# Folding a block's running maximum over its key tiles by two in-place maxima instead of one strided reduce

## The chip, the core and the metric

The kernel runs on one core of a Trainium2 chip. The time is the device time of one execution in microseconds (us). A core has five engines that run side by side, each with its own instruction queue: TensorE (PE), VectorE (DVE), ScalarE (ACT), GpSimd (POOL) and SyncE (SP). They are ordered among each other by semaphores only: an instruction adds to one when it is done, and another engine's queue waits until it has reached a value.

## The reference, cut to what matters

One attention layer with an unusual score function, times a gate that a mixture of experts makes; 4096 tokens of 256 features.

```python
xn = _layernorm(x)
q, k, v = xn @ Wq.T + bq, xn @ Wk.T + bk, xn @ Wv.T + bv
qk = q @ k.T                                   # 4096 x 4096
theta = 0.5 + 0.2 * sigmoid(qk) + 0.15 * tanh(qk) + 0.1 * relu(qk)
attn = softmax(theta, axis=-1)
s = (attn @ v) @ Wo.T + bo
g = silu(sum over the top 2 of 8 experts of gate * (xn @ We.T + be))
out = x + s * g
```

The softmax is made stable by subtracting a row's maximum. Since theta grows with qk, and its other terms are bounded, the kernel takes the maximum of relu(qk) over the keys, one value for each query.

## The kernel before, in words

The first 190 us or so hold the layer norm, the projections and the routing, and then the experts' products, together with the scores of the first block. The attention loop follows. Queries are taken in 16 blocks (`j`) of 256. For one block the 4096 keys are passed in 8 steps (`c`, `CPB` = 8) of four key tiles of 128 (`KPC` = 4), so that a step's scores are a tile of 128 keys (partitions) by 4 by 256 queries, 128x1024 in the profile. Steps are numbered through: `s` = 8 j + c, 128 in all (`NS`). The loop from L1138 on (and its like on every engine) begins with step 8 (`EARLY`).

In each step:

- PE makes the scores of step s (`score`, L747, 24 matmuls) and then the products of the probabilities of step s - 12 with the values (`weigh`, L1123 to L1125, 24 matmuls). Before `score(s)` it waits for `b_done`, theta of step s - 2, since the two score tiles in PSUM alternate.
- ACT takes tanh of half the scores (L753), later tanh of the scores (L757), and of step s - 10 the exponential (L1191) and the rounding to the high part (`p_hi`, L1196).
- DVE takes the running maximum (L766, or L763 in a block's first step, into `zmax`, 128x1024), adds the relu term (L770), and later adds the tanh term (`theta`, L775, which releases `b_done`).
- POOL subtracts the row maximum from step s - 9 (L1307, `ring<-ring,top_z`) and takes the low part of the probabilities of step s - 10 (L1315, `p_lo<-ring,p_hi`). In the last four steps of each block it issues a gather of the experts' results too (L1299).

In the last step of a block (c = 7) `zmax` holds a maximum for each key position, key tile and query. DVE folds its four key tiles into one (L1276, `zfold`, 128x256) between the relu term and theta, and counts `folded`. In the next step PE waits for that, between `score` and `weigh`, and transposes `zfold` (`maxima`, L1131 to L1135, into `ps_m`). DVE reduces along the rows (L1264, `row_max`), PE spreads the result by two more transposes (L1155), ACT copies it to `top_z` (L1170), and POOL subtracts it. In the last 8 steps of the kernel DVE takes over POOL's two subtractions (L1247, L1254; `low_last` from two steps sooner).

The first block is handled in the part before the loop. It folds by two maxima already (L987, L989), with the semaphore `fold_step` between them. The order of work on each engine is the order of the lines in the loop's body; it is written by hand.

Of the kernel before, what the change touches and what calls it, by code (L numbers as in the profile page):

```python
# [9 lines left out]
ALU = mybir.AluOpType  # L10
ACT = mybir.ActivationFunctionType
AX = mybir.AxisListType
# [46 lines left out]
def after(engine, semaphore, count):  # L59
    if count > 0:  # L60
        engine.wait_ge(semaphore, count)
# [27 lines left out]
def build(nc, x, wq, wk, wv, wo_t, small, gate_0, expert_rows, expert_0, bo, out):  # L89
# [6 lines left out]
    with ctx:  # L96
        def sb(name, shape, dt=F32, where=ctx, side="left"):
            return where.enter_context(nc.sbuf_tensor(name, shape, dt, side=side))
# [155 lines left out]
        with nc.Block() as block:  # L254

            with ExitStack() as ph:
# [30 lines left out]
                @block.sync  # L287
                def _(sp):
                    load_x(sp, 0)
                    sp.dma_start(wv_sb[:], rows(wv)).then_inc(v_in, 16)  # L290
                    sp.dma_start(wo_sb[:], rows(wo_t)).then_inc(o_in, 16)
                    load_x(sp, 1)
                    load_x(sp, 2)
                    sp.dma_start(wq_sb[:], rows(wq)).then_inc(qk_in, 16)
                    sp.dma_start(wk_sb[:], rows(wk)).then_inc(qk_in, 16)
                    sp.dma_start(ew0[:], expert_0.partition_broadcast(P)).then_inc(ew0_in, 16)
                    for k in (1, 0):
                        sp.dma_start(ew[:, k, :], expert_rows[k * P:(k + 1) * P, :]).then_inc(ew_in[k], 16)
# [401 lines left out]
            zmax = sb("zmax", [P, KPC, GW], F32, att)  # L700
# [10 lines left out]
            folded, zt_ready, max_done, top_ready, top_done = map(sem, ("folded", "zt_ready", "max_done", "top_ready", "top_done"))  # L711
            d_done, exp_done, fold_step = map(sem, ("d_done", "exp_done", "fold_step"))
# [46 lines left out]
            def running_max(dve, s):  # L759
                dve.wait_ge(th_done, s + 1)  # L760
                if s % CPB == 0:
                    after(dve, d_done, s if s == CPB else 0)
                    nc.vector.tensor_scalar(zmax[:], chunk_ps(s), 0.0, None, ALU.max).then_inc(c_done, 1)  # L763
                else:
                    dve.wait_ge(c_done, s)
                    nc.vector.scalar_tensor_tensor(zmax[:], chunk_ps(s), 0.0, zmax[:], ALU.max, ALU.max).then_inc(c_done, 1)  # L766
# [238 lines left out]
            with ExitStack() as ph:  # L1005
# [5 lines left out]
                zfold = sb("zfold", [P, GW], F32, ph)  # L1011
# [46 lines left out]
                def tiles_at(step, s):  # L1058
                    return [(j, q) for j in range(NB) for q in range(GT) if step(j, q) == s]
# [8 lines left out]
                def gate_parts(i):  # L1068
                    return (yg[:, i % GT, 0], yg[:, i % GT, 0]) if late(i) else (ps_w[:, 0], ps_w[:, 1])
# [137 lines left out]
                @block.vector  # L1207
                def _(dve):
                    def mix(i):
                        dve.wait_ge(y1_done, i + 1)  # L1210
                        g = yg[:, i % GT, 1]
                        nc.vector.scalar_tensor_tensor(g, g, weight[:, i, 1:2], gate_parts(i)[0], ALU.mult, ALU.add).then_inc(mix_done, 1)

                    def gate(i):
                        dve.wait_ge(tanh_done, i + 1)
                        g = yg[:, i % GT, 1]
                        nc.vector.scalar_tensor_tensor(g, gate_parts(i)[1], 1.0, g, ALU.add, ALU.mult).then_inc(g_done, 1)

                    def outputs(j):
                        dve.wait_ge(pv_done, CPB * (j + 1))  # L1220
                        nc.vector.reciprocal(rinv[:], ps_o[:, :, D:D + 1]).then_inc(rinv_done, 1)
                        dve.wait_ge(rinv_done, j + 1)
                        dve.wait_ge(g_done, GT * (j + 1))
                        for q in range(GT):
                            nc.vector.scalar_tensor_tensor(ps_o[:, q, 0:D], ps_o[:, q, 0:D], rinv[:, q], yg[:, q, 1],
                                                           ALU.mult, ALU.mult).then_inc(gated, 1)
                        for q in range(GT):
                            dve.wait_ge(gated, GT * j + q + 1)
                            dve.wait_ge(x_loaded[q], 16 * (j + 1))
                            nc.vector.tensor_tensor(x_in3[:, q], ps_o[:, q, 0:D], x_in3[:, q], ALU.add).then_inc(att_done, 1)  # L1230

                    def last_outputs():
                        dve.wait_ge(g_done, NT)
                        for q in range(GT):
                            dve.wait_ge(q_done, q + 1)
                            nc.vector.reciprocal(rinv[:, q], last_o[:, q, D:D + 1]).then_inc(rinv_done, 1)
                            dve.wait_ge(rinv_done, NB - 1 + q + 1)
                            nc.vector.scalar_tensor_tensor(last_o[:, q, 0:D], last_o[:, q, 0:D], rinv[:, q], yg[:, q, 1],
                                                           ALU.mult, ALU.mult).then_inc(gated, 1)
                            dve.wait_ge(gated, GT * (NB - 1) + q + 1)  # L1240
                            dve.wait_ge(x_loaded[q], 16 * NB)
                            nc.vector.tensor_tensor(x_in3[:, q], last_o[:, q, 0:D], x_in3[:, q], ALU.add).then_inc(att_done, 1)

                    def shift_last(d):
                        dve.wait_ge(top_done, NB)
                        dve.wait_ge(b_done, d + 1)
                        nc.vector.tensor_tensor(ring[d % RING][:], ring[d % RING][:],  # L1247
                                                top_z[:, (NB - 1) % 2].broadcast_to([P, KPC, GW]), ALU.subtract
                                                ).then_inc(d_last, 1)

                    def low_last(e):
                        dve.wait_ge(p_hi_done, e + 1)
                        dve.wait_ge(pv_done, e - PBUF + 1)
                        nc.vector.tensor_tensor(p_lo[:, e % PBUF], ring[e % RING][:], p_hi[:, e % PBUF].bitcast(F32), ALU.subtract  # L1254
                                                ).then_inc(p_lo_last, 1)

                    for s in range(EARLY, NS + PV_LAG):
                        j, c = s // CPB, s % CPB
                        if s < NS:
                            for j2, q in tiles_at(mix_step, s):  # L1260
                                mix(GT * j2 + q)
                        if c == 0 and 1 < j <= NB:
                            dve.wait_ge(zt_ready, j)
                            nc.vector.tensor_reduce(row_max[:], ps_m[:, 0].rearrange("p (q n) -> p q n", q=GT), AX.X, ALU.max  # L1264
                                                    ).then_inc(max_done, 1)
                        if LAST <= s - SHIFT_LAG < NS:
                            shift_last(s - SHIFT_LAG)
                        if LOW_LAST <= s - EXP_LAG < NS:
                            low_last(s - EXP_LAG)
                        if s < NS:  # L1270
                            running_max(dve, s)
                            add_relu(s)
                            if c == CPB - 1:
                                dve.wait_ge(c_done, s + 1)
                                after(dve, zt_ready, j)
                                nc.vector.tensor_reduce(zfold[:], zmax[:].rearrange("p k q -> p q k"), AX.X, ALU.max  # L1276
                                                        ).then_inc(folded, 1)
                        if s >= NS:
                            for j2, q in tiles_at(mix_step, s):
                                mix(GT * j2 + q)  # L1280
                        for j2, q in tiles_at(gate_step, s):
                            gate(GT * j2 + q)
                        if s >= PV_LAG and (s - PV_LAG) % CPB == CPB - 1:
                            if s - PV_LAG < NS - 1:
                                outputs((s - PV_LAG) // CPB)
                            else:
                                last_outputs()
                        if s < NS:
                            theta(dve, s)
# [71 lines left out]
```

## Time and profile before

| | us |
|---|---|
| median of 3 runs | 959.9 |
| lowest and highest of them | 958.44, 960.06 |
| the profiled execution | 958.36 |
| its span, from first to last instruction | 956.6 |

The profile shows one execution. Times on an engine's timeline are the start and the length of an instruction, in us from the start of the span. Lengths of neighbours on one engine overlap by a few hundredths, as the next one starts when the last is draining. "idle before <-X" names what ended an engine's wait. Matmul ends are modelled: their starts, 0.12 us apart, are what to read.

### The profile page before, as it was taken

To read this page: it belongs to the slowest core of one execution; us is meant where nothing else is said; L and a number is where in the kernel's file an instruction comes from. 1 tells how busy PE (TensorE), PEld (TensorE's weight loads), DVE (VectorE), ACT (ScalarE), POOL (GpSimd) and SP (SyncE) were. 2 spreads that over 40 slices of the span, in tenths; PEclk is the share of its full clock that TensorE was granted. 3 is DMA by queue.
4 is the path that set the end of the run, shared out by engine and by line. 5 is a ranking of instruction groups with operands and counts; after the bars stand their busy time and mean duration, and the time that the engine had idled before them with its cause. 6 is when DMAs were issued, how large, how long until landed. Compare 5 with 4: busy or idle time off the path is not lost.

```text
span 956.6 us, 18939 instructions
## 1 busy us (share of the span) xinstructions
PE 917.3 (96%) x7530; PEld 903.9 (94%) x7530; DVE 672.5 (70%) x891; ACT 629.5 (66%) x784; POOL 709.3 (74%) x424
## 2 busy tenths in 40 slices
PE   5898999899999999999999999999999999999988
PEld 5798898888999999999999999999999999999987
DVE  7677875434777777777777767777777676767787
ACT  2664355456676767677767777677767676767675
POOL 2677700071469898989898989898989898989853
PEclk9899999999999999999999999999999999999999
DMA  9776547774011010101010101010101010100101
GB/s 309 270 258 215 178 135 217 204 228 149 12 34 58 10 62 6 62 12 57 16 53 22 50 23 45 23 46 23 45 28 40 28 40 29 39 29 17 34 12 56
DMA packets 53864, 75.95 MB, mean 79 GB/s; under 512 B 6033, under 2 KB 35218, under 8 KB 53394
## 3 DMA queue, kind: packets, MB, share of 16 engines
q1 hardware_dynamic: 41728, 47.72, 16.6%
q0 software_dynamic: 6144, 16.79, 5.6%
q10 hardware_dynamic: 5906, 10.24, 2.9%
q8 instruction: 60, 0.98, 0.4%
q14 instruction: 26, 0.21, 0.1%
HBM read 39.60 MB, written 35.13 MB: 78 GB/s over the span
## 4 chain that ended last, share of the span: by engine, by line
POOL 46%; PE 23%; issue 19%; DVE 5%; ACT 4%; DMA 3%; SPq 0%; POOLq 0%; ACTq 0%; DVEq 0%
POOL p_lo L1315 25%; POOL ring L1307 15%; PE ps_s L747 7%; POOL yg L1299 6%; PE ps_y L816 3%; PE ps_o L1123 2%; PE ps_o L1125 2%; PE ps_o L1124 2%; DMA expert_out_scratch<-y_sb 1%; PE ps_v L458 1%; DMA x_all<-in_x 1%; PE ps_t L804 1%; PE ps_v L445 1%; ACT x_all L211 1%; PE ps_r L471 1%
## 5 line engine op out<-in xcount | busy, mean ns | idle before, releaser
L1315 POOL TENSOR_TENSOR p_lo<-ring,p_hi 128x1024 fp32r<-128x1024 f32 x118 | 283.7, 2404 | 90.9 <-ACT p_hi L1196 90.9
L747 PE MATMUL ps_s<-xq_hi,k_hi 128*128 128x256 f32 x1008 | 285.6, 283 | 1.9 <-issue 1.7
L747 PE MATMUL ps_s<-xq_lo,k_hi 128*128 128x256 f32 x1008 | 284.5, 282 | 0.0
L747 PE MATMUL ps_s<-xq_hi,k_lo 128*128 128x256 f32 x1008 | 284.5, 282 | 0.0
L1123 PE MATMUL ps_o<-vals,p_hi 128*128 128x258 f32 x960 | 273.0, 284 | 5.6 <-POOL p_lo L1315 3.5
L1307 POOL TENSOR_TENSOR ring<-ring,top_z 128x1024 f32<-128x1024 f32 x112 | 271.1, 2420 | 1.0
L1125 PE MATMUL ps_o<-vals,p_lo 128*128 128x258 f32 x960 | 271.0, 282 | 0.0
L1124 PE MATMUL ps_o<-vals,p_hi 128*128 128x256 f32 x960 | 270.7, 282 | 0.0
L775 DVE SCALAR_TENSOR_TENSOR ring<-ps_s,ring 128x1024 f32<-128x1024 f32 x126 | 153.9, 1222 | 117.4 <-ACT ps_s L757 117.4
L753 ACT ACTIVATE ring<-ps_s 128x1024 f32<-128x1024 f32 x126 | 129.5, 1028 | 103.9 <-PE ps_s L747 103.0
L1196 ACT CAST p_hi<-ring 128x1024 fp32r<-128x1024 f32 x128 | 134.5, 1050 | 93.4 <-PE ps_o L1125 89.4
L747 PEld LDWEIGHTS ps_s<-xq_hi,k_hi 128*128 128x128 f32 x1008 | 191.1, 190 | 2.7 <-issue 2.1
L747 PEld LDWEIGHTS ps_s<-xq_lo,k_hi 128*128 128x128 f32 x1008 | 191.0, 189 | 0.0
L747 PEld LDWEIGHTS ps_s<-xq_hi,k_lo 128*128 128x128 f32 x1008 | 190.8, 189 | 0.0
L1123 PEld LDWEIGHTS ps_o<-vals,p_hi 128*128 128x128 f32 x960 | 181.5, 189 | 6.7 <-POOL p_lo L1315 4.3
L766 DVE SCALAR_TENSOR_TENSOR zmax<-ps_s,zmax 128x1024 f32<-128x1024 f32 x110 | 134.7, 1225 | 72.0 <-ACT ring L753 70.9
L1125 PEld LDWEIGHTS ps_o<-vals,p_lo 128*128 128x128 f32 x960 | 181.9, 189 | 0.0
L1124 PEld LDWEIGHTS ps_o<-vals,p_hi 128*128 128x128 f32 x960 | 181.4, 189 | 0.0
L770 DVE SCALAR_TENSOR_TENSOR ring<-ps_s,ring 128x1024 f32<-128x1024 f32 x126 | 153.0, 1214 | 0.0
L757 ACT ACTIVATE ps_s<-ps_s 128x1024 f32<-128x1024 f32 x126 | 127.0, 1008 | 14.1 <-DVE ring L770 13.5
L1191 ACT ACTIVATE ring<-ring 128x1024 f32<-128x1024 f32 x124 | 130.3, 1051 | 2.4 <-DVE ring L1247 1.7
L432 POOL DMA_INDIRECT expert_rows_scratch<-x_all,slot x64 | 64.1, 1002 | 25.8 <-issue 22.2
(224 smaller groups left out, 1181.5 us busy)
## 6 DMA issues: line engine op xcount, KB each, us to landing
xr<-expert_rows_scratch SPq DMA_DIRECT2D x39, 256.0 KB, 3.5
expert_out_scratch<-y_sb ACTq DMA_DIRECT2D x39, 256.0 KB, 3.4
xn_t_scratch<-k_hi SPq DMA_DIRECT2D x16, 256.0 KB, 3.5
xn_t_scratch<-k_lo SPq DMA_DIRECT2D x16, 256.0 KB, 3.9
xq_hi<-xn_t_scratch SPq DMA_DIRECT2D x16, 256.0 KB, 2.6
xq_lo<-xn_t_scratch SPq DMA_DIRECT2D x16, 256.0 KB, 2.9
x_in<-in_x SPq DMA_DIRECT2D x32, 128.0 KB, 2.1
out_y<-x_in SPq DMA_DIRECT2D x32, 128.0 KB, 1.8
```

The lines of the kernel that those rows point to most:

```text
L747: mm = nc.tensor.matmul(chunk_ps(s)[:, kt, :], left, right, start=n == 0, stop=n == 3 * KD - 1)
L753: nc.scalar.activation(ring[s % RING][:], chunk_ps(s), ACT.Tanh, scale=0.5).then_inc(th_done, 1)
L766: nc.vector.scalar_tensor_tensor(zmax[:], chunk_ps(s), 0.0, zmax[:], ALU.max, ALU.max).then_inc(c_done, 1)
L770: nc.vector.scalar_tensor_tensor(er[:], chunk_ps(s), 0.0, er[:], ALU.max, ALU.add).then_inc(a_done, 1)
L775: nc.vector.scalar_tensor_tensor(er[:], chunk_ps(s), 1.5, er[:], ALU.mult, ALU.add).then_inc(b_done, 1)
L1123: nc.tensor.matmul(o[:, 0:VW], hi, v[:, 0:VW], start=begin, stop=False, skip_group_check=True)
L1124: nc.tensor.matmul(o[:, 0:D], hi, v[:, VW:VW + D], start=False, stop=False, skip_group_check=True)
L1125: mm = nc.tensor.matmul(o[:, 0:VW], lo, v[:, 0:VW], start=False, stop=end, skip_group_check=True)
L1191: nc.scalar.activation(er[:], er[:], ACT.Exp, scale=0.1).then_inc(exp_done, 1)
L1196: nc.scalar.copy(p_hi[:, e % PBUF], er[:]).then_inc(p_hi_done, 1)
L1307: nc.gpsimd.tensor_tensor(ring[d % RING][:], ring[d % RING][:], top_z[:, d // CPB % 2].broadcast_to([P, KPC, GW]), ALU.subtract).then_inc( ...
L1315: nc.gpsimd.tensor_tensor(p_lo[:, e % PBUF], ring[e % RING][:], p_hi[:, e % PBUF].bitcast(F32), ALU.subtract).then_inc(p_lo_done, 1)
```

## The change

In the last step of blocks 1 to 15 the strided reduce over the key tiles is replaced by two maxima of whole rows: first key tiles 2 and 3 onto 0 and 1, in place (128x512), then tile 1 onto tile 0, into `zfold` (128x256). Between them DVE waits for its own first result by `fold_step`, whose count goes on from block 0. What waited for the fold waits for the second maximum.

```diff
                             if c == CPB - 1:
                                 dve.wait_ge(c_done, s + 1)
                                 after(dve, zt_ready, j)
-                                nc.vector.tensor_reduce(zfold[:], zmax[:].rearrange("p k q -> p q k"), AX.X, ALU.max
-                                                        ).then_inc(folded, 1)
+                                nc.vector.tensor_tensor(zmax[:, 0:2], zmax[:, 0:2], zmax[:, 2:4], ALU.max).then_inc(fold_step, 1)
+                                dve.wait_ge(fold_step, j + 1)
+                                nc.vector.tensor_tensor(zfold[:], zmax[:, 0], zmax[:, 1], ALU.max).then_inc(folded, 1)
```

## Rows read from the trace of the kernel before

**Rows 1.** Page, part 1: busy us (share of span) and instructions, TensorE.
```profile
PE 917.3 (96%) x7530; PEld 903.9 (94%) x7530; DVE 672.5 (70%) x891; ACT 629.5 (66%) x784; POOL 709.3 (74%) x424
```

**Rows 2.** Windows: us, then busy us and instructions by engine, clock, DMA, GB/s; steady stretch.
```profile
345.00:908.00 563.00, 563.00 (x4708) 562.99 (x4707) 408.19 (x424) 403.57 (x448) 510.23 (x244) 1.00 0.11 34
```

**Rows 3.** Lines by form (busy us, mean ns, idle) and timeline (start, us, engine): fold forms.
```profile
L1276 DVE TENSOR_REDUCE zfold<-zmax 128x256 f32<-128x1024 f32 x15 | 30.6, 2037 | 0.0
...
182.62 0.68 DVE L987 TENSOR_TENSOR zmax<-zmax 128x512 f32<-128x512 f32 x1
183.34 0.42 DVE L989 TENSOR_TENSOR zmax<-zmax 128x256 f32<-128x256 f32 x1
```

**Rows 4.** Timeline, DVE, one steady block: start us, us, line, tiles.
```profile
543.05 2.03 DVE L1276 TENSOR_REDUCE zfold<-zmax 128x256 f32<-128x1024 f32 x1
545.01 1.21 DVE L775 SCALAR_TENSOR_TENSOR ring<-ps_s,ring 128x1024 f32<-128x1024 f32 x1
...
546.53 0.41 DVE L1264 TENSOR_REDUCE row_max<-ps_m 128x2 f32<-128x256 f32 x1
```

**Rows 5.** Timeline, PE and its weight loads, around the two pairs of transposes.
```profile
545.08 0.28 PE L747 MATMUL ps_s<-xq_hi,k_lo 128*128 128x256 f32 x1
...
545.34 0.37 PE L1123 MATMUL ps_o<-vals,p_hi 128*128 128x258 f32 x1
...
545.14 0.20 PEld L1134 LDWEIGHTS ps_m<-ident,zfold 128*128 128x128 f32 x2
...
548.19 0.28 PE L1125 MATMUL ps_o<-vals,p_lo 128*128 128x258 f32 x1
...
548.44 0.36 PE L747 MATMUL ps_s<-xq_hi,k_hi 128*128 128x256 f32 x1
```

**Rows 6.** Timeline, POOL, the same block.
```profile
541.84 2.41 POOL L1307 TENSOR_TENSOR ring<-ring,top_z 128x1024 f32<-128x1024 f32 x1
544.22 2.41 POOL L1315 TENSOR_TENSOR p_lo<-ring,p_hi 128x1024 fp32r<-128x1024 f32 x1
546.78 0.97 POOL L1299 DMA_INDIRECT yg<-expert_out_scratch,y_row  x1 [0.16 <-issue]
```

**Rows 7.** Timeline, POOL and DVE, first and last steady fold.
```profile
309.81 2.43 POOL L1307 TENSOR_TENSOR ring<-ring,top_z 128x1024 f32<-128x1024 f32 x1
...
310.99 2.04 DVE L1276 TENSOR_REDUCE zfold<-zmax 128x256 f32<-128x1024 f32 x1
...
866.91 2.42 POOL L1307 TENSOR_TENSOR ring<-ring,top_z 128x1024 f32<-128x1024 f32 x1
...
868.08 2.05 DVE L1276 TENSOR_REDUCE zfold<-zmax 128x256 f32<-128x1024 f32 x1
```

**Rows 8.** Timeline, DVE and POOL, last stretch.
```profile
918.51 1.23 DVE L1254 TENSOR_TENSOR p_lo<-ring,p_hi 128x1024 fp32r<-128x1024 f32 x1 [0.45 <-ACT p_hi L1196]
919.66 2.63 DVE L1212 SCALAR_TENSOR_TENSOR yg<-yg,weight 128x256 f32<-128x256 f32 x1
...
925.66 0.48 DVE L1212 SCALAR_TENSOR_TENSOR yg<-yg,weight 128x256 f32<-128x256 f32 x1
...
919.22 2.79 POOL L1307 TENSOR_TENSOR ring<-ring,top_z 128x1024 f32<-128x1024 f32 x1
```

**Rows 9.** Timeline, POOL, a gather of the last stretch.
```profile
933.28 2.03 POOL L1299 DMA_INDIRECT yg<-expert_out_scratch,y_row  x1 [11.28 <-DVE x_in L1230]
```

**Rows 10.** Timeline, PE at the first fold of the loop.
```profile
268.36 0.44 PE L1134 MATMUL ps_m<-ident,zfold 128*128 128x128 f32 x2 [0.43 <-DVE zfold L1276]
```

**Rows 11.** Timeline, DVE, POOL and PE at the last fold.
```profile
914.54 2.06 DVE L1276 TENSOR_REDUCE zfold<-zmax 128x256 f32<-128x1024 f32 x1
...
915.69 2.38 POOL L1315 TENSOR_TENSOR p_lo<-ring,p_hi 128x1024 fp32r<-128x1024 f32 x1
...
918.13 0.39 PE L1123 MATMUL ps_o<-vals,p_hi 128*128 128x258 f32 x1 [1.03 <-POOL p_lo L1315]
```

**Rows 12.** Windows, the stretch at the lower clock (columns as in Rows 2).
```profile
24.00:28.00 4.00, 2.22 (x10) 1.82 (x11) 3.62 (x17) 2.17 (x6) 2.52 (x12) 0.52 1.02 397
```

## The prediction

> **What bounds the kernel now.** I read the page from its top: in part 1 TensorE is busy for nearly the whole span [rows 1]. Then the windows view, because a share over the span is a mean over stages: in the 563 us from 345 to 908 us, which hold the steady part of the attention loop, PE is busy for all 563 us at the full granted clock, while DVE is busy for 408 us [rows 2]. The waits of PE in that stretch are none. So in the steady part only PE's own work sets the pace, and an operation that gets shorter on DVE can give back nothing there. The chain of waits names POOL for 46% of the span, but since PE has no idle time in that stretch this is only the route by which the view goes backwards; I don't use it.
>
> The next question is how close the fold stands to PE. The reduce takes 2.04 us, 15 times [rows 3]. It is the third of the DVE operations that follow a tile of scores, and PE wants its result at `maxima` (L1134). In the block that I follow, it runs from 543.05 to 545.08 us [rows 4], and the weight load of the transposes starts at 545.14 [rows 5], 0.06 after its end. This holds in each of the 13 steady blocks. Yet PE loses nothing: from the last score matmul over the two transposes to the next matmul it takes 0.26 us (545.08 to 545.34), and over the other pair of transposes (L1155), whose input is long there, 0.25 us (548.19 to 548.44) [rows 5]. The fold is thus just in time: sooner is worth at most 0.01 us a block, later is paid by PE in full, at once. That makes the sign hang on what the two new instructions take *where they stand*, not on what they take alone.
>
> **What it removes, adds and moves.** Removed: 15 reduces of 2.04 us. Added: 15 times a maximum of 128x512 onto 128x512, a wait of DVE for its own first result, and a maximum of 128x256. The trace has the same pair once, in block 0 (L987, L989): 0.68 us, a start 0.04 after the first one's end, 0.42 us [rows 3]. Alone the pair takes 1.14 us, 0.90 less than the reduce. By that price the fold would end at 544.2, and PE, which can't come before 545.08, would gain nothing.
>
> But in block 0 POOL was idle then. In the loop it is not: its subtraction `ring<-ring,top_z` (L1307) runs from 541.84 to 544.25, the next, `p_lo<-ring,p_hi` (L1315), starts at 544.22 with no gap and ends at 546.63, and a gather follows at 546.78 [rows 6]. The fold is issued 1.21 us into the first of these. The offset is the same from the first steady fold (310.99 against 309.81, 1.18 us) to the last (868.08 against 866.91, 1.17 us), 13 in all [rows 7]. The reduce, with one input, runs beside POOL at its usual length. The new maxima read two inputs from SBUF, as the POOL subtractions do.
>
> What such a pair does beside POOL is shown in the last stretch [rows 8]. DVE's L1254 (two SBUF inputs) runs from 918.51 to 919.74; POOL's L1307 is issued at 919.22 and takes 2.79 us, not 2.42: it was held until about 919.59, that is until 0.15 before the DVE operation's end. DVE's next, L1212 (again two SBUF inputs), is issued at 919.66 and takes 2.63 us; the same form takes 0.48 us at 925.66, when POOL is idle. It ends at 922.29, 0.28 after POOL's end at 922.01. So I read: of two such operations, the one that runs keeps the other out until its end, and at DVE's change from L1254 to L1212 the waiting POOL went first. Nothing else explains 2.63 us, since its input (an ACT result) was there before and no wait on a semaphore counts as duration. A gather, in contrast, is itself held by such DVE operations (2.03 us at 933.28 [rows 9], 0.97 at 546.78) and doesn't hold them.
>
> The Trainium skill ("SBUF — State Buffer", Who interferes with whom) says the same more widely: a VectorE instruction with two SBUF inputs contends with a GpSimd instruction that reads SBUF, and a reduce never does on this chip. By that page the exchange speaks against the change; by the price alone (block 0) it would be a saving of 0.90 us each. [Rows 8] agree with the page.
>
> Now the steady block, step by step. Maximum 1 is issued at 543.05 and held until POOL's L1307 ends, 544.25. A held operation of 256 columns ended 0.28 after POOL; 256 more columns cost 0.26 (0.68 less 0.42), so it ends at 544.79. POOL's L1315 has been waiting since 544.22 and runs from 0.15 before that, 544.64, to 547.05. Maximum 2 must first see the semaphore, so it comes 0.04 after maximum 1, finds POOL running and is held: 547.05 + 0.28 = 547.33. The fold ends 2.25 us later than now (545.08), and PE, with no slack, stands idle for 2.25 us.
>
> Which of the two wins at 544.22 is not shown. If POOL's L1315 goes first, maximum 1 waits until 546.63 and ends at 547.17, maximum 2 runs beside the gather to 547.63: 2.55 us. I take 2.25, since in [rows 8] the one that had waited got its turn, and keep 2.55 for the range.
>
> **What is queued behind it.** DVE's theta (L775) starts with the fold's end and moves by the same amount, then mix and `row_max` (L1264, now 546.53 [rows 4]). PE needs `row_max` only after 24 matmuls (548.19), which move with PE; so no second wait. Theta of this step is needed at the second score tile from here, also after PE's shift. POOL's L1315 ends at 547.05 instead of 546.63 and is needed by PE over 4 us later. POOL has some idle time in each block, so it comes back to the same place before the next fold, and the loss repeats: 13 x 2.25 = 29.3 us.
>
> The two other folds. In the first (266.3 us) POOL has nothing to do, so the pair takes 1.14 us, and PE's present wait of 0.43 us [rows 10] goes: -0.4. What is late next there is PE's own order of work. In the last one (914.54) the pair meets L1307 and L1315 in the same way (915.69 [rows 11]) and ends near 918.7; but PE waits there already until 918.13 for L1315 [rows 11], and what follows hangs on POOL and ACT, which don't move much: PE's shift of 0.8 us shrinks to about 0.3 by the end. I book +0.3, with 0 and 2.3 as bounds.
>
> Sum: 956.6 + 29.3 - 0.4 + 0.3 = 985.8 us of span. Around the span lie 1.8 us (958.4 less 956.6), which gives 987.5 for a run such as the profiled one; the median of the runs is 1.5 above that run, so **989.0 us**, 3.0% slower.
>
> **Rivals.**
> 1. *POOL goes first at the change.* 13 x 2.55 = 33.2, with the same ends: 993 us. For it: POOL's operations follow each other without a gap, and [rows 8] show POOL slipping in between two DVE operations. Against it: there POOL was the one that had waited; here DVE is.
> 2. *No hold, or one that doesn't bear on these maxima.* The pair takes 1.14 us, PE stays the bound, and only the first fold's 0.4 us is won: 959.5 us, no change that can be told. It decides as soon as the pair's hold is under 0.90 us, for then the fold ends no later than now. For it: the pair of block 0; against it: the 2.63 us row, which is a single one and of another operation (a scalar_tensor_tensor).
> 3. *One hold only.* Maximum 2 slips in before POOL's L1315: the fold ends at 544.79 + 0.04 + 0.42 = 545.25, 0.17 late, 13 times: 2.2 us, so 962 us. Against it: the semaphore between the two maxima, and that POOL needed no gap at 919.7.
> 4. *The clock falls after each stall.* From 24 to 28 us, after a thin stretch, the granted clock was 0.52 [rows 12], the lower level (1.2 GHz). If the matmuls after each stall ran at half rate for 4 us, 13 x 2 us would come on top: about 1015 us. Against it: around the present waits of about 1 us in the last stretch the clock is 1.00.
>
> **How the numbers follow.** Forecast (held twice, DVE's turn first) 0.50; rival 1 0.27; rival 2 0.09; rival 3 0.07; rival 4 0.04; the rest, 0.03, is a loss that strikes only some blocks. The first two make 0.77; with uncertainties of 0.3 us a block (4 us) below the forecast and 2 us of the ends above rival 1 the range is 983 to 996, and the cases left out hold about 0.2. A measurement of this kernel can tell about 0.2% (2 us) from no change. Faster: 0.02 (nothing in the steady part can pay for it). Same: rival 2 and a part of rival 3, 0.11. Slower: 0.87.
>
> **What would show it.** In the profile after: maximum 1 (128x512) at about 1.7 us and maximum 2 (128x256) at about 2.5 us in 13 or 14 of 15, and at 0.68 and 0.42 in the first; under rival 1 about 4.1 and 0.45; under rival 2 0.7 and 0.4 everywhere. PE should have a wait of about 2.2 us for the fold at L1134, 13 times, and POOL's L1315 beside it should be some 0.4 us longer than 2.40 (under rival 1 not). The distance from fold to fold should be 48.7 us, not 46.4 ((868.08 - 310.99) / 12 [rows 7]). Wrong would be: long maxima with no wait of PE, which would mean that the fold had slack; or a PE wait with short maxima.

## The result, and the profile after

| | before | after |
|---|---|---|
| median, us | 959.9 | 1003.0 (1001.0 to 1004.2) |
| profiled execution, us | 958.4 | 1003.2 |
| its span, us | 956.6 | 1001.4 |

The ratio is 1.045 (95% interval 1.043 to 1.047). The forecast was 989.0 us, range 983 to 996: slower was right, but 43 us were lost where 29 were forecast.

The page of the changed kernel, part 1 and the line of the granted clock (tenths, 40 slices), beside [rows 1]:

```profile
PE 934.8 (93%) x7530; PEld 919.1 (92%) x7530; DVE 705.6 (70%) x906; ACT 629.6 (63%) x784; POOL 712.6 (71%) x424
...
PEclk8899999999999999999999999999999999999999
```

PE is busy for 17.5 us more, though its instructions are the same, and idle for 27.3 us more ((1001.4 - 934.8) less (956.6 - 917.3)). So two things happened to PE: it waits, and part of its work got slower. The slices of the clock line are too coarse to show the second.

The timeline of DVE (start us, length us) at the first fold and at a steady one; it answers to [rows 3, 4]:

```profile
266.89 0.68 DVE L1276 TENSOR_TENSOR zmax<-zmax 128x512 f32<-128x512 f32 x1
267.60 0.42 DVE L1278 TENSOR_TENSOR zfold<-zmax 128x256 f32<-128x256 f32 x1
...
560.15 4.08 DVE L1276 TENSOR_TENSOR zmax<-zmax 128x512 f32<-128x512 f32 x1
564.26 0.42 DVE L1278 TENSOR_TENSOR zfold<-zmax 128x256 f32<-128x256 f32 x1
```

At the first fold, where POOL is idle, the pair has the lengths of block 0. In the 14 others the first maximum takes 4.08 to 4.15 us and the second 0.42. POOL beside the steady one, which answers to [rows 6]:

```profile
558.93 2.42 POOL L1308 TENSOR_TENSOR ring<-ring,top_z 128x1024 f32<-128x1024 f32 x1
561.30 2.37 POOL L1316 TENSOR_TENSOR p_lo<-ring,p_hi 128x1024 fp32r<-128x1024 f32 x1
563.83 1.24 POOL L1300 DMA_INDIRECT yg<-expert_out_scratch,y_row  x1 [0.16 <-issue]
```

The first maximum is issued at 560.15, 1.22 us into POOL's first subtraction. It outlasts that one (561.35) *and* the next (563.67), and ends 0.56 later at 564.23. The gather behind takes 1.24 us instead of 0.97; it lies beside the end of DVE's two maxima, as the long gather of [rows 9] lay beside DVE operations with two SBUF inputs. POOL's second subtraction is not lengthened (2.37). So the two POOL operations went through as one piece, and by the time DVE issued the second maximum POOL had no subtraction to start.

PE's waits from 300 to 958 us (line, what it waited for: us in total, times, longest); before, that view had no row for L1134 in the steady part:

```profile
PE ps_m L1134 <- DVE zfold L1278: 30.1, 13, 2.4
```

The wait (30.1 / 13 = 2.3 us) is counted from the modelled end of the last matmul. What it costs is better read from one fold to the next: in five of the 13 distances between the folds that start at 310.81 and 959.26 it is 48.96 us on average (48.91 to 48.99), against 46.43 before ((914.54 - 310.99) / 13 [rows 7, 11]). That is 2.53 us, and the fold's own lateness is practically all of it: over the 13 folds it takes 4.56 us from start to end on average against 2.04, 2.52 more (in the block shown 564.68 - 560.15 = 4.53 against 2.03).

The other eight distances are 50.46 us on average (50.41 to 50.52), 1.50 us more. The windows view shows why. Columns: us, then for PE, PEld, DVE, ACT and POOL busy us and instructions, then the granted clock, DMA share, GB/s. First the time after a stall of a short distance, then after that of the next fold, a long one:

```profile
315.00:319.00 4.00, 3.56 (x30) 3.56 (x31) 4.00 (x6) 1.51 (x3) 3.19 (x2) 1.00 0.12 33
364.00:366.00 2.00, 1.60 (x11) 1.60 (x12) 2.00 (x4) 0.09 (x1) 1.98 (x2) 0.82 0.24 61
366.00:368.00 2.00, 2.00 (x11) 2.00 (x11) 2.00 (x3) 1.27 (x2) 1.14 (x1) 0.50 0.01 4
368.00:370.00 2.00, 2.00 (x17) 2.00 (x16) 0.80 (x2) 0.68 (x1) 0.00 (x0) 0.83 0.00 0
```

After the second stall the clock goes down from 1.00 to 0.50, the lower of the two levels (1.2 GHz), for a little over 3 us. The matmuls of `weigh` start 0.12 us apart in the one case and 0.21 in the other:

```profile
316.21 0.28 PE L1124 MATMUL ps_o<-vals,p_hi 128*128 128x256 f32 x1
316.33 0.28 PE L1125 MATMUL ps_o<-vals,p_lo 128*128 128x258 f32 x1
...
366.15 0.42 PE L1123 MATMUL ps_o<-vals,p_hi 128*128 128x258 f32 x1
366.36 0.42 PE L1124 MATMUL ps_o<-vals,p_hi 128*128 128x256 f32 x1
```

Both stalls have the same length (2.32 and 2.31 us), so the wait alone doesn't tell which one the clock answers.

The account: 13 x 2.53 = 32.9 us for waits, 8 x 1.50 = 12.0 for the clock, together 44.9; the spans differ by 44.8. The beginning and the last stretch (42.1 us from the last fold's start to the end in both) give and take nothing.

### The profile page after: what moved, and what is told of

Read it like the earlier page. It is cut to its first block, busy times and chain, and to the rows that moved or that the text cites. A ratio compares the mean times of both kernels' runs of the same rounds, so it can differ in the third digit from the quotient of the medians.

```text
span 1001.4 us, 18954 instructions
## 1 busy us (share of the span) xinstructions
PE 934.8 (93%) x7530; PEld 919.1 (92%) x7530; DVE 705.6 (70%) x906; ACT 629.6 (63%) x784; POOL 712.6 (71%) x424
## 4 chain that ended last, share of the span: by engine, by line
PE 72%; DVE 13%; ACT 5%; issue 5%; DMA 3%; POOL 1%; ACTq 0%; SPq 0%; DVEq 0%; POOLq 0%
PE ps_s L747 31%; PE ps_o L1123 10%; PE ps_o L1125 10%; PE ps_o L1124 10%; DVE zmax L1276 6%; PE ps_y L816 2%; DMA expert_out_scratch<-y_sb 2%; ACT ring L753 2%; DVE ring L770 2%; PE ps_v L458 1%; DMA x_all<-in_x 1%; PE ps_v L445 1%; PE ps_t L804 1%; ACT x_all L211 1%; PE ps_r L471 1%
## 5 line engine op out<-in xcount | busy, mean ns | idle before, releaser
L1123 PE MATMUL ps_o<-vals,p_hi 128*128 128x258 f32 x960 | 278.4, 290 | 3.4 <-POOL p_lo L1316 2.3
L1125 PE MATMUL ps_o<-vals,p_lo 128*128 128x258 f32 x960 | 276.6, 288 | 0.0
L1124 PE MATMUL ps_o<-vals,p_hi 128*128 128x256 f32 x960 | 276.5, 288 | 0.0
L775 DVE SCALAR_TENSOR_TENSOR ring<-ps_s,ring 128x1024 f32<-128x1024 f32 x126 | 154.0, 1222 | 129.2 <-ACT ps_s L757 129.2
L1123 PEld LDWEIGHTS ps_o<-vals,p_hi 128*128 128x128 f32 x960 | 187.1, 195 | 4.4 <-POOL p_lo L1316 2.9
L1125 PEld LDWEIGHTS ps_o<-vals,p_lo 128*128 128x128 f32 x960 | 188.0, 196 | 0.0
L1124 PEld LDWEIGHTS ps_o<-vals,p_hi 128*128 128x128 f32 x960 | 187.1, 195 | 0.0
L1300 POOL DMA_INDIRECT yg<-expert_out_scratch,y_row x64 | 69.7, 1090 | 21.9 <-DVE x_in L1230 11.5
```

Source lines behind the costliest of these rows:

```text
L775: nc.vector.scalar_tensor_tensor(er[:], chunk_ps(s), 1.5, er[:], ALU.mult, ALU.add).then_inc(b_done, 1)
L1123: nc.tensor.matmul(o[:, 0:VW], hi, v[:, 0:VW], start=begin, stop=False, skip_group_check=True)
L1124: nc.tensor.matmul(o[:, 0:D], hi, v[:, VW:VW + D], start=False, stop=False, skip_group_check=True)
L1125: mm = nc.tensor.matmul(o[:, 0:VW], lo, v[:, 0:VW], start=False, stop=end, skip_group_check=True)
```

## Experiments

**The operands.** The changed kernel, with the second input of each maximum read from PSUM. Operation, shapes, semaphore and place stay.

```diff
-nc.vector.tensor_tensor(zmax[:, 0:2], zmax[:, 0:2], zmax[:, 2:4], ALU.max).then_inc(fold_step, 1)
+right1, right2 = (ps_m[:, 0:2], ps_m[:, 0]) if j > 1 else (zmax[:, 2:4], zmax[:, 1])
+nc.vector.tensor_tensor(zmax[:, 0:2], zmax[:, 0:2], right1, ALU.max).then_inc(fold_step, 1)
 dve.wait_ge(fold_step, j + 1)
-nc.vector.tensor_tensor(zfold[:], zmax[:, 0], zmax[:, 1], ALU.max).then_inc(folded, 1)
+nc.vector.tensor_tensor(zfold[:], zmax[:, 0], right2, ALU.max).then_inc(folded, 1)
```

> The changed kernel, but from block 2 on the second input of each of the two maxima is read from PSUM (the tile ps_m, which nobody writes at that time) instead of zmax: same operations, shapes, semaphore and place. The row maximum that is subtracted is then not the fold of all key tiles. Theory (two SBUF inputs are held out by POOL's SBUF-reading subtractions): the maxima take 0.7 and 0.4 us in all blocks but block 1, PE has no wait at L1134 there, 960 to 964 us (block 1 keeps its long pair, +2.5 us, perhaps +1.5 for the clock). Rival (the in-place pair or its semaphore is itself slow in the loop): first maximum still about 4.1 us, time about 1003 us.

Measured: 957.2 us, ratio to the kernel before 0.999 (0.997 to 1.001). Timelines of DVE, POOL and PE:

```profile
541.12 0.68 DVE L1277 TENSOR_TENSOR zmax<-zmax,ps_m 128x512 f32<-128x512 f32 x1
541.83 0.42 DVE L1279 TENSOR_TENSOR zfold<-zmax,ps_m 128x256 f32<-128x256 f32 x1
...
539.89 2.41 POOL L1309 TENSOR_TENSOR ring<-ring,top_z 128x1024 f32<-128x1024 f32 x1
542.25 2.40 POOL L1317 TENSOR_TENSOR p_lo<-ring,p_hi 128x1024 fp32r<-128x1024 f32 x1
...
543.14 0.29 PE L747 MATMUL ps_s<-xq_hi,k_lo 128*128 128x256 f32 x1
543.26 0.38 PE L1134 MATMUL ps_m<-ident,zfold 128*128 128x128 f32 x2
543.40 0.36 PE L1123 MATMUL ps_o<-vals,p_hi 128*128 128x258 f32 x1
```

This is the run that decides. The same two maxima, beside the same two POOL subtractions, at the same offset of 1.23 us, take 0.68 and 0.42 us as soon as one input isn't in SBUF. It shows a second thing: the fold now ends at 542.25, 0.9 us sooner than a reduce would, and PE's matmuls keep their old spacing (543.14, 543.26, 543.40). Sooner is worth nothing, as the forecast had it. (The expectation's remark on block 1 was mistaken: its fold is the one near 265 us, where POOL is idle, so that pair wasn't long either.)

**Two steps without the second input.** The same two steps and semaphore, as reduces, the first into a tile of its own.

```diff
-nc.vector.tensor_tensor(zmax[:, 0:2], zmax[:, 0:2], zmax[:, 2:4], ALU.max).then_inc(fold_step, 1)
+nc.vector.tensor_reduce(zhalf[:], zmax[:].rearrange("p (a b) q -> p b q a", a=2), AX.X, ALU.max).then_inc(fold_step, 1)
 dve.wait_ge(fold_step, j + 1)
-nc.vector.tensor_tensor(zfold[:], zmax[:, 0], zmax[:, 1], ALU.max).then_inc(folded, 1)
+nc.vector.tensor_reduce(zfold[:], zhalf[:].rearrange("p k q -> p q k"), AX.X, ALU.max).then_inc(folded, 1)
```

> The fold in the same two steps with the same semaphore, but each step a tensor_reduce with one input: 128x1024 onto 128x512 (a tile of its own), then 128x512 onto 128x256. Theory: a reduce is never held by POOL, so both have lengths that don't vary from block to block, 1.2 to 2.0 us and 0.7 to 1.1 us by the reduce of before (2.04 us for 1024 columns); the fold then takes 1.9 to 3.1 us, PE pays what is over 2.04: 959 to 974 us. Rival (two steps with a semaphore are what costs): about 1003 us.

Measured: 959.5 us, ratio 1.001 (1.000 to 1.003). DVE:

```profile
545.15 1.25 DVE L1277 TENSOR_REDUCE zhalf<-zmax 128x512 f32<-128x1024 f32 x1
546.44 0.71 DVE L1279 TENSOR_REDUCE zfold<-zhalf 128x256 f32<-128x512 f32 x1
```

The fold takes 2.0 us from start to end, as the one reduce does, in every block, and there is no wait of PE. Neither the second step nor the wait between them costs anything that shows.

**POOL's work taken away.** In the last step of a block POOL's two subtractions are cut to 4 of 256 queries (the other 252 are left out):

```diff
+n = GW if s % CPB != CPB - 1 else 4
-nc.gpsimd.tensor_tensor(ring[d % RING][:], ring[d % RING][:],
-                        top_z[:, d // CPB % 2].broadcast_to([P, KPC, GW]), ALU.subtract
+nc.gpsimd.tensor_tensor(ring[d % RING][:, :, 0:n], ring[d % RING][:, :, 0:n],
+                        top_z[:, d // CPB % 2, :, 0:n].broadcast_to([P, KPC, n]), ALU.subtract
...
```

> The changed kernel, with POOL's two subtractions of the last step of each block done on 4 of 256 queries only (the rest of those steps is left out): the same instructions, semaphores and order, each a few tenths of a us long. Theory (the hold is as long as POOL's operation): maxima 0.7 and 0.4 us, at most 0.3 us more, no wait of PE, 958 to 962 us. Rival (hold by something else): 4.1 us and 1003 us.

Measured: 953.6 us. DVE and POOL:

```profile
539.73 0.68 DVE L1276 TENSOR_TENSOR zmax<-zmax 128x512 f32<-128x512 f32 x1
540.45 0.44 DVE L1278 TENSOR_TENSOR zfold<-zmax 128x256 f32<-128x256 f32 x1
...
538.50 0.23 POOL L1309 TENSOR_TENSOR ring<-ring,top_z 128x16 f32<-128x16 f32 x1
540.39 0.22 POOL L1318 TENSOR_TENSOR p_lo<-ring,p_hi 128x16 fp32r<-128x16 f32 x1 [1.67 <-ACT p_hi L1196]
```

Or they are replaced by memsets of the same tiles, which leaves out both subtractions:

```diff
-nc.gpsimd.tensor_tensor(er[:], er[:], top_z[:, d // CPB % 2].broadcast_to([P, KPC, GW]), ALU.subtract)
+nc.gpsimd.memset(er[:], 0.0)
...
```

> The changed kernel, with POOL's two subtractions of the last step of each block replaced by memsets of the same tiles (so the probabilities of those steps are wrong): POOL then writes SBUF beside the maxima but reads nothing. If only POOL's reads hold the maxima out: 0.7 and 0.4 us, no wait of PE, 958 to 962 us. If any POOL operation on SBUF does: the maxima last until the memsets end, 2 us or more together over the 1.1 us they need, 975 to 1003 us.

Measured: 954.9 us. DVE and POOL:

```profile
539.13 0.68 DVE L1276 TENSOR_TENSOR zmax<-zmax 128x512 f32<-128x512 f32 x1
539.85 0.43 DVE L1278 TENSOR_TENSOR zfold<-zmax 128x256 f32<-128x256 f32 x1
...
537.88 0.97 POOL L1312 MEMSET ring<- 128x1024 f32 x1
539.77 0.96 POOL L1322 MEMSET p_lo<- 128x1024 f32 x1 [0.92 <-ACT p_hi L1196]
```

In both the hold is gone: 0.68 and 0.43 or 0.44 us, no wait of PE. The second run says a little more. The first memset is over before the fold begins (538.85), but the second maximum lies with its whole length in the second memset: a POOL operation that only writes SBUF didn't hold this one. That the first maximum wouldn't be held by a memset wasn't seen. Both times are under the kernel before, and 3 to 4 us under what was expected. The distances between folds are the old 46.4 us. The difference lies in when the first fold comes (263 to 264 us against 266.3; in the profiles here this varies between 263 and 268 us among kernels that are the same up to there) and, by 2 to 3 us, in the last stretch, where POOL's work is partly left out.

**How late is paid.** The kernel before with a reduce too many: of the full size,

```diff
+nc.vector.tensor_reduce(zfold[:], zmax[:].rearrange("p k q -> p q k"), AX.X, ALU.max).then_inc(fold_step, 1)
+dve.wait_ge(fold_step, j + 1)
 nc.vector.tensor_reduce(zfold[:], zmax[:].rearrange("p k q -> p q k"), AX.X, ALU.max).then_inc(folded, 1)
```

> The kernel before, with its reduce done twice in a row (the first result is thrown away): the fold ends 2.0 us later in every block, with nothing that POOL could hold. Theory (the fold stands just in time, every us late is paid by PE): PE waits 1.9 to 2.0 us at L1134 13 times, at least 26 us, 986 us; if the granted clock falls after waits of this length too, up to 998 us. Rival (a late fold is partly hidden and it was the port that cost): under 975 us.

Measured: 986.2 us, ratio 1.028 (1.025 to 1.031). DVE (the added reduce; its own, of 1.92 us, follows at 558.04) and PE at that fold, then PE and the windows view at the first fold of the loop:

```profile
555.97 2.04 DVE L1276 TENSOR_REDUCE zfold<-zmax 128x256 f32<-128x1024 f32 x1
...
560.01 0.44 PE L1134 MATMUL ps_m<-ident,zfold 128*128 128x128 f32 x2 [1.74 <-DVE zfold L1278]
...
270.68 0.69 PE L1134 MATMUL ps_m<-ident,zfold 128*128 128x128 f32 x2 [2.36 <-DVE zfold L1278]
272.00:274.00 2.00, 2.00 (x12) 2.00 (x11) 2.00 (x4) 1.79 (x3) 0.00 (x0) 0.52 0.00 0
```

and of half the size (`zmax[:, 0:2]` in the added line):

> The kernel before, with a reduce of half the size (128x512 onto 128x256, 0.70 us) ahead of its own. The fold ends 0.7 us later in every block. Theory (every us late is paid by PE, and the clock stays up after short waits): PE waits 0.6 to 0.7 us at L1134, 13 x 0.7 = 9 us, 967 to 970 us, distances from fold to fold all 47.1 us. Rival (PE has slack of a few tenths that a small delay doesn't use up): 960 to 963 us.

Measured: 968.1 us, ratio 1.010 (1.007 to 1.013). DVE (the added reduce) and PE:

```profile
546.54 0.70 DVE L1276 TENSOR_REDUCE zfold<-zmax 128x256 f32<-128x512 f32 x1
...
549.34 0.44 PE L1134 MATMUL ps_m<-ident,zfold 128*128 128x128 f32 x2 [0.49 <-DVE zfold L1278]
```

The distances from fold to fold are 48.38 us ((943.04 - 314.17) / 13) and 47.13 us ((923.56 - 310.88) / 13): 1.95 and 0.70 us more than before, for folds that end 1.95 and 0.70 us later. So there is no slack to use up, with no held operation in play at all. In both no distance stands out, so the clock didn't fall after waits that the view shows as about 1.75 and 0.49 us. At the first fold of the kernel with the full reduce, where the wait is 2.36 us, as long as those of the changed kernel, it did fall (0.52 in the windows line above). So the fall needs no held maximum.

**The clock.** The changed kernel, with dummy matmuls on PE in the time of the wait. 36 of them were too many:

```diff
 if c == 0 and 1 < j < NB:
+    after(pe, top_done, j - 1)
+    busy(ps_m[:, 1, 0:P], 36)
     maxima(j)
```

> The changed kernel, with 36 small dummy matmuls on PE ahead of the transposes of each block 2 to 15, in the time in which PE stands idle now. Theory (hold, and beside it the granted clock falls after the idle time): the first maximum stays at 4.1 us and the distance from fold to fold is 48.9 to 49.1 us in all blocks instead of 48.9 or 50.5; granted clock 1.00 throughout; about 991 us. Rival (the 1.5 us more in 8 of the 13 blocks are another wait, not the clock): about 1003 us.

Measured: 1070.9 us. The expectation's time was missed, because a dummy costs 0.22 us: they took 8.0 us a block and PE came to the fold long after it. So it says little on the stall; the same with 10:

> The changed kernel with 10 dummy matmuls ahead of the fold's transposes (36 took 8.0 us a block, 0.22 us each, so 10 fill 2.2 us of PE's wait of 2.3 us). Theory (hold, and beside it the granted clock falls after the idle time): the first maximum stays at 4.1 us, PE waits 0.1 to 0.3 us for the fold, every distance from fold to fold is 48.9 to 49.1 us, the granted clock is 1.00 throughout, 989 to 993 us. Rival (what comes on top in 8 of 13 blocks is no matter of the clock): 8 distances of 50.4 us, about 1003 us.

Measured: 991.8 us, ratio 1.034 (1.031 to 1.037). DVE, PE (the view shows the 10 dummies as 20 matmuls) and the window over the 13 distances, whose columns are those of the windows above:

```profile
555.14 4.07 DVE L1278 TENSOR_TENSOR zmax<-zmax 128x512 f32<-128x512 f32 x1
559.25 0.43 DVE L1280 TENSOR_TENSOR zfold<-zmax 128x256 f32<-128x256 f32 x1
...
557.28 2.40 PE L195 MATMUL ps_m<-ident 128*128 128x128 f32 x20
559.73 0.44 PE L1134 MATMUL ps_m<-ident,zfold 128*128 128x128 f32 x2
...
311.00:948.00 637.00, 636.01 (x5312) 633.54 (x5312) 471.40 (x469) 433.32 (x482) 550.59 (x262) 1.00 0.11 32
```

The same window of the changed kernel:

```profile
311.00:959.00 648.00, 617.89 (x5042) 615.22 (x5041) 470.18 (x468) 432.27 (x482) 549.64 (x261) 0.98 0.10 31
```

The maxima are as long as ever, the fold ends as late, and PE's transposes start 0.05 us behind its end. But the clock is 1.00 over the whole stretch instead of 0.98, and all 13 distances lie between 48.89 and 49.01 us. 11.2 us of the 43 are back (1003.0 - 991.8), by work that computes nothing. The clock's part is thereby shown: it is PE's idleness, not the fold's lateness, that costs it.

**Where PE meets the fold.** The changed kernel, with the fold's transposes behind `weigh` on PE, and those of `row_max` behind the next score tile.

```diff
-if c == 0 and 1 < j < NB:
-    maxima(j)
+if c == 1 and 1 < j < NB:
+    tops(j)              # the transposes of row_max, of L1151 to L1156
 for w, tiles in weigh_parts(s):
     weigh(w, tiles)
-if s == NS:
+if c == 0 and 1 < j <= NB:
     maxima(j)
```

> The changed kernel, with the transposes of the fold moved on PE behind the 24 matmuls of weigh (2.9 us later) and the transposes of row_max behind the next score tile. Theory (the loss is PE's wait at L1134 alone): the maxima stay long (4.1 us) but PE no longer waits for them; 960 to 966 us, the upper end if DVE, which now waits for the later transposes, makes the next theta late. Rival (the long maxima cost time by what is queued behind them on DVE): 985 us or more.

Measured: 967.5 us, ratio 1.009 (1.006 to 1.012). DVE, and PE's waits in the steady part:

```profile
546.57 4.08 DVE L1279 TENSOR_TENSOR zmax<-zmax 128x512 f32<-128x512 f32 x1
...
PE ps_s L747 <- DVE ring L775: 5.0, 13, 0.4
```

The hold is the same, and four fifths of its price are gone, since PE no longer asks for the fold while it is held. What is left is 0.64 us a block ((923.15 - 311.20) / 13 = 47.07): now theta (L775), which stands behind the long maximum in DVE's queue, is late for the score tile after next. The view shows 5.0 us of such waits; the other 3.3 of the 8.3 us (13 x 0.64) are not accounted for. The time is 1.5 us over the range of the expectation. It is a repair of the loss, not a gain on the kernel before.

**Who gets the turn.** A memset of 64 columns between POOL's two subtractions:

```diff
+if s % CPB == CPB - 1:
+    nc.gpsimd.memset(gap[:], 0.0)
 pool.wait_ge(p_hi_done, e + 1)
```

> The changed kernel, with a small memset (64 columns) on POOL between its two subtractions in the last step of each block, so that they no longer follow each other without a gap. If DVE lost its turn only because POOL's subtractions are back to back, the first maximum now gets in after the first subtraction (about 1.7 us) and the second is held by the next one (about 2.5 us); the fold ends 0.3 us sooner than in the changed kernel, about 999 us. If a gap of this kind doesn't give DVE the turn, the first maximum stays at 4.1 us and the time at about 1003 us.

Measured: 1006.3 us (1005.9, 1006.7). POOL and DVE:

```profile
559.38 2.41 POOL L1309 TENSOR_TENSOR ring<-ring,top_z 128x1024 f32<-128x1024 f32 x1
561.72 0.16 POOL L1316 MEMSET gap<- 128x64 f32 x1
561.83 2.37 POOL L1319 TENSOR_TENSOR p_lo<-ring,p_hi 128x1024 fp32r<-128x1024 f32 x1
...
560.61 4.14 DVE L1277 TENSOR_TENSOR zmax<-zmax 128x512 f32<-128x512 f32 x1
```

The gap between the two subtractions, 0.04 us with the memset in it (561.79 to 561.83), didn't let DVE in; the first maximum is only a little longer (4.14 to 4.24 us in the 14 folds). The span is 2.5 us longer than that of the changed kernel (1003.9 against 1001.4): nine of the 13 distances are long ones instead of eight, and both kinds are a little longer, by 0.06 and 0.10 us on average. With the gather moved there instead:

```diff
+if s % CPB == CPB - 1:
+    gathers(s)
 for e in casts(s):
     ...                  # p_lo, L1315
-gathers(s)
+if s % CPB != CPB - 1:
+    gathers(s)
```

> The changed kernel, with POOL's gather of a block's last step issued between its two subtractions instead of behind them, so that the first maximum meets the end of one subtraction and then an operation of about 1 us that doesn't read tiles. Theory (DVE gets its turn as soon as POOL has no subtraction directly behind): first maximum about 1.7 us, second 0.4 us, fold about 2.2 us against 2.03 us of the reduce, PE pays 0.1 to 0.2 us a block, 960 to 964 us. Rival (a held DVE operation waits until POOL's queue of subtractions is through, wherever the gather stands): first maximum 4.1 us or more, 1003 us or more.

Measured: 962.3 us, ratio 1.003 (1.002 to 1.005). POOL and DVE:

```profile
543.64 2.41 POOL L1316 TENSOR_TENSOR ring<-ring,top_z 128x1024 f32<-128x1024 f32 x1
546.22 1.24 POOL L1300 DMA_INDIRECT yg<-expert_out_scratch,y_row  x1 [0.16 <-issue]
547.48 2.41 POOL L1326 TENSOR_TENSOR p_lo<-ring,p_hi 128x1024 fp32r<-128x1024 f32 x1
...
544.88 1.74 DVE L1276 TENSOR_TENSOR zmax<-zmax 128x512 f32<-128x512 f32 x1
546.65 0.42 DVE L1278 TENSOR_TENSOR zfold<-zmax 128x256 f32<-128x256 f32 x1
```

The first maximum now takes 1.74 us, that is until 0.57 after the end of the one subtraction it met, and the second 0.42: both are through before POOL's next subtraction. Whether it was the gather's length, its kind or the 0.16 us of idle POOL ahead of it that let DVE in, these runs don't separate. The fold takes 2.19 us; the distances are 46.61 us ((917.82 - 311.84) / 13), 0.18 more than before. One line's place on POOL is worth 41 of the 43 us.

**The pair where POOL is idle.** The kernel before, with the two maxima in block 1 only (`if j == 1:` the pair, `else:` the reduce).

> The kernel before, with the two maxima in block 1 only, where POOL has nothing to do, and the reduce in the others. Theory: in block 1 the pair takes 0.68 and 0.42 us, PE's wait of 0.43 us for that fold is gone, the rest is as before: 0.4 us less, not to be told apart in the time (959 to 960 us beside 959.9). Rival (the form is slow anywhere): PE's wait grows.

Measured: 957.5 us (12 runs), ratio 0.999 (0.997 to 1.000). PE at that fold, which answers to [rows 10]:

```profile
265.83 0.38 PE L1134 MATMUL ps_m<-ident,zfold 128*128 128x128 f32 x2
```

The wait of 0.43 us is gone; in the time it can't be told. That is all that these maxima have to give in this kernel.

## Why the prediction was right or wrong

- *The fold stands just in time; sooner gives nothing, later is paid in full.* Right. Sooner: the PSUM run, 0.9 us sooner, same distances. Later: folds 0.70, 1.95 and 2.52 us late cost 0.70, 1.95 and 2.53 us a block.
- *Two SBUF inputs beside POOL's subtractions are held, a reduce isn't.* Right, and read from one row of 2.63 us [rows 8]. The PSUM run shows that it hangs on the second input's memory, not on the form or the place. The Trainium skill ("SBUF — State Buffer", Who interferes with whom) says that two SBUF inputs contend with a GpSimd instruction that reads SBUF and not with one that only writes it: the PSUM run agrees with the first half, the memset run with the second, for one maximum of two.
- *DVE's turn comes at the change between POOL's two subtractions, since it has waited longer.* Wrong, and this is the step at which the forecast went to the wrong case. Rival 1 had it: POOL's next one goes first. It named the first maximum at about 4.1 us, the second at about 0.45 and POOL's subtraction not lengthened; measured are 4.1, 0.42 and 2.37. It priced the delay at 2.55 us; measured 2.53. In [rows 8] POOL got its turn between two DVE operations without a gap, and I read that as "who has waited goes first"; here DVE had waited for 1.2 us and didn't. Not even a memset of 0.16 us in between was enough, while a gather was. This step cost 0.28 us x 13 = 3.6 us of the error.
- *The clock.* Wrong, and the larger part of the error. The forecast took no cost for it and gave rival 4 a chance of 0.04, on the ground that the clock stays at 1.00 around waits of about 1 us, though the wait that it forecast was twice as long as any of those. It fell after 8 of 13 stalls, for 1.50 us each (the rival had 2 us after every one): 12.0 us.
- *The ends.* The first fold gained its 0.4 us in PE's wait, the last stretch has its length as before. Booked were -0.4 and +0.3, in sum the -0.1 us that was measured (44.8 less 44.9).
- *The range* left out the sum of rivals 1 and 4, which are no alternatives: 33 us of hold with 12 us of clock. Each was weighed as a case by itself; a longer stall makes the other likelier.

Of the 14.0 us between 989.0 and 1003.0, 12.0 are the clock and 3.6 the turn, together 15.6, which is the whole difference of the spans (1001.4 against 985.8). The remaining 1.6, with the other sign, lie in how one execution stands to the median: the forecast added 1.5 us for a median above the profiled run, and in the changed kernel the median is 0.2 under it.

## What to carry to other kernels

Price an instruction in the place where it will run: the same pair took 1.1 us beside an idle POOL and 4.5 us beside POOL's subtractions, so before a one-input DVE operation is exchanged for one with two SBUF inputs, look at what POOL does from its issue on, and count every POOL operation that follows without a gap. Ask then who waits: a delay of a producer that is just in time is paid in full, and moving the consumer by 24 matmuls, or one gather on POOL, took back most of it without touching the producer. And a stall that comes again in every block is not only its own length: on PE the slower matmuls behind it added a third.

## What the runs showed of the hardware that was not expected

- A held DVE operation stayed out over two POOL subtractions in a row (2.42 and 2.37 us), also with a memset of 0.16 us between them (4.14 to 4.24 us), and got in before a gather (1.73 to 1.83 us).
- Of 13 stalls with the same shown length (2.29 to 2.35 us) the granted clock fell after eight and not after five; after waits shown as about 1.75 us it fell after none of 13, and in that same kernel it fell at the one wait of 2.36 us. What tells the eight from the five was not found.
- The reduce over four key tiles took 2.04 us for 1024 columns, but over two key tiles 1.25 us for the same 1024: its time doesn't follow from the columns that it reads alone.
